# Order of values and scores on TensorE in a step of a software-pipelined cross attention

**Trace summary.** How to read it: one execution, slowest core, us unless ns; L and a number is a source line. 1 busy time by engine, 2 the same in 40 slices (tenths; PEclk the granted TensorE clock), 3 DMA queues, 4 the chain that set the end, 5 groups by cost and what they waited for, 6 DMA issues and landing times. The chain is left out here.

```text
span 5137.9 us, 164634 instructions
## 1 busy us (share of the span) xinstructions
PE 4291.9 (84%) x66734; PEld 2532.0 (49%) x66734; DVE 3840.2 (75%) x7190; ACT 3057.5 (60%) x6807; POOL 1918.8 (37%) x2298
## 2 busy tenths in 40 slices
PE   4769999999975758999999987687864999999997
PEld 3535555555533524555555543366542555555553
DVE  3878888888834867888988874343346888888985
ACT  1526777777742525777777773243432777777774
POOL 2233333333202226565655620000005565565650
PEclk6569999999986568999999998698976999999998
DMA  1224444444300213444444420255003344444431
GB/s 43 62 53 104 105 100 102 102 106 106 74 6 21 62 34 90 97 103 89 100 95 97 100 48 6 68 171 150 1 1 85 87 100 94 96 101 88 100 86 30
DMA packets 377238, 406.35 MB, mean 79 GB/s; under 512 B 111260, under 2 KB 293916, under 8 KB 376232
## 3 DMA queue, kind: packets, MB, share of 16 engines
q1 hardware_dynamic: 376488, 395.82, 33.6%
HBM read 131.28 MB, written 2.25 MB: 26 GB/s over the span
## 5 line engine op out<-in xcount | busy, mean ns | idle before, releaser
L1338 DVE TRANSPOSE_TENSOR_REDUCE cross_block_max<-cross_psum 128x25 f32<-128x800 f32 x2304 | 2268.5, 1005 | 397.2 <-PE cross_psum L1146 357.4
L1278 ACT ACTIVATE cross_prob<-cross_psum 128x400 f32<-128x400 f32 x4608 | 2065.4, 501 | 456.2 <-PE cross_psum L1190 285.4
L1202 PE MATMUL cross_psum<-cross_prob,cross_v_and_ones 128*32 128x200 f32 x18432 | 1278.7, 348 | 79.0 <-DVEq L552 68.1
L1146 PE MATMUL cross_psum<-cross_q_packed,cross_k_packed 64*128 64x100 bf16 x18432 | 828.0, 209 | 126.0 <-DVE cross_block_max L1338 116.8
L1146 PEld LDWEIGHTS cross_psum<-cross_q_packed,cross_k_packed 64*128 64x128 bf16 x18432 | 479.4, 95 | 918.1 <-DVE cross_block_max L1338 481.6
L1190 PE MATMUL cross_psum<-cross_q_packed,cross_k_packed 64*128 64x100 bf16 x18432 | 821.1, 206 | 53.1 <-ACT cross_prob L1278 33.8
L1092 POOL CAST cross_k_part<-cross_k_rest 128x512 bf16<-128x512 f32 x288 | 177.0, 615 | 1251.6 <-ACT cross_k_rest L1251 1251.6
L1190 PEld LDWEIGHTS cross_psum<-cross_q_packed,cross_k_packed 64*128 64x128 bf16 x18432 | 545.6, 94 | 172.2 <-ACT cross_prob L1278 79.4
L1202 PEld LDWEIGHTS cross_psum<-cross_prob,cross_v_and_ones 128*32 128x32 f32 x18432 | 367.1, 108 | 281.3 <-DVEq L552 77.6
L1169 PE MATMUL cross_psum<-cross_ctx_channels,cross_w 128*128 128x512 f32 x576 | 342.2, 679 | 37.1 <-DMA cross_ctx_channels<-in_ctx_t 25.6
L1094 POOL TENSOR_TENSOR cross_k_rest<-cross_k_rest,cross_k_part 128x512 f32<-128x512 f32 x288 | 333.9, 1159 | 53.9 <-POOL cross_k_part L1095 36.0
(11 more groups left out here) (210 smaller groups left out, 4920.5 us busy)
## 6 DMA issues: line engine op xcount, KB each, us to landing
cross_k_packed<-cross_k_part SPq DMA_DIRECT2D x576, 384.0 KB
cross_ctx_tokens<-in_ctx_n SPq DMA_DIRECT2D x64, 704.0 KB, 4.6
attend_ctx_channels<-in_ctx_t SPq DMA_DIRECT2D x32, 722.0 KB, 8.2
cross_ctx_channels<-in_ctx_t SPq DMA_DIRECT2D x32, 704.0 KB, 5.3
attend_ctx_tokens<-in_ctx_n SPq DMA_DIRECT2D x32, 665.5 KB
cross_q_packed<-cross_q_part SPq DMA_DIRECT2D x576, 25.0 KB
self_q_packed<-self_q_part SPq DMA_DIRECT2D x96, 100.0 KB
self_k_packed<-self_k_part SPq DMA_DIRECT2D x96, 100.0 KB
```

What stands on the lines that cost most here:

```text
L1146: mm = pe.matmul(flat[:, o:o + TOK], kx[rn][rows, pr, k0:k0 + P], qx[rn][rows, pr, :], start=True, stop=True, tile_position=(a * SLOT, 0))
L1202: mm = pe.matmul(ps[32 * j:32 * j + 32, SUM, half_ * 2 * TOK:(half_ + 1) * 2 * TOK], v[rv][:, c0:c0 + 32], prob[:, k % PROBS, :, j * TOK:( ...
L1278: act.activation(prob[:, k % PROBS, a, :], ps[:, bank_of("S", u, a, r), 0:GT], ACT.Exp, scale=ISQ).then_inc(prob_ready, 1)
L1338: dve.tensor_reduce(bmax[:, u, :], flat[:, base:base + 2 * GT].rearrange("p (k i) -> p k i", i=32), AX.X, ALU.max, apply_transpose=True).t ...
```

**Starting point.**

| | before |
|---|---|
| time, median of 3 runs | 5136.39 us (5135.99 to 5139.17) |
| the profiled execution's own time | 5139.64 us |
| its span in the trace | 5137.9 us |
| TensorE (PE) busy | 4291.9 us, 84% |
| VectorE (DVE) busy | 3840.2 us, 75% |
| ScalarE (ACT) busy | 3057.5 us, 60% |
| GpSimd (POOL) busy | 1918.8 us, 37% |
| mean granted TensorE clock | 0.89 |

**Task.**

```python
def mha(q, k, v):                       # q: 32 x 100 x 128, k and v: 32 x 1444 x 128
    qh, kh, vh = (split into 16 heads of 8 channels)
    scores = jnp.einsum('bqhd,bkhd->bhqk', qh, kh) / jnp.sqrt(8)
    attn = jax.nn.softmax(scores, axis=-1)
    return jnp.einsum('bhqk,bkhd->bqhd', attn, vh)
```

**Patch.** In the TensorE program of a round, the call of `scores(u)` moves from between `maxima(u)` and `values(...)` to behind `values(...)`. The other engines' programs, the buffers, the ring and all waits stay as they are.

```diff
                                 if nxt:
                                     maxima(u)
-                                if exists("S", u, b):
-                                    scores(u)
                                 us = (u - LATE) % NU
                                 if us < 2 and prev:
                                     values(b - 1, (r + 2) % 3, NU - 2 + us)
                                 elif us >= 2 and exists("S", u, b):
                                     bb, rv = (b, r) if u >= LATE else (b - 1, (r + 2) % 3)
                                     values(bb, rv, us - 2)
+                                if exists("S", u, b):
+                                    scores(u)
```

**Effect.** New time over old: 1.019, so slower.

| | before | after |
|---|---|---|
| time, median | 5137.78 us (4 runs, 5135.99 to 5139.96) | 5231.81 us (4 runs, 5223.73 to 5239.97) |
| ratio to before | | 1.019, 95% interval 1.0173 to 1.0207 |
| the profiled execution's own time | 5139.64 us | 5232.49 us |
| its span | 5137.9 us | 5230.6 us |
| PE / DVE / ACT busy | 4291.9 / 3840.2 / 3057.5 us | 4334.4 / 3850.6 / 3115.9 us |

The change made the kernel slower by 1.9% (1.7 to 2.1%), about 94 us. The instructions are the same in number (164634), the clock is the same; only distances between them differ.

The account below looks back on a forecast made before the run. The prediction took VectorE's reductions to bound plain steps and TensorE to bound steps with a projection or turn. It summed 5136 + 48 (second key projection) + 32 (context turns) = 5216 us, range 5155 to 5275 us.

Parts of the forecast that it names:

- Plain steps (without a projection or turn) do not move: In rows of plain steps: VectorE's pace, one reduction of 1.0 us each, holds, so the new order moves nothing.
- Where a projection or turn stands, TensorE sets the pace and its delays reach the end: In steps with a projection or turn: VectorE idles 357 us for TensorE's maxima, about 3.7 us in each of 96 rounds.
- The second key projection waits for the first exponential: At the second key projection: its bank is emptied about 0.5 us later in each of 96 rounds, 48 us.
- Context turns: In two stages, 64 rounds: later exponentials delay evictions, next turn about 0.35 us late, estimated 0.5 us a round, 32 us.
- The values' wait for the sums to be read: In step 10: this wait now holds the scores as well, but VectorE lags there, so priced at nothing.
- Faster because values fill the scores' wait for ScalarE's banks: On TensorE: values fill 33.8 us of idle time, giving about 5102 us; chance 0.09 of faster by over 0.2%.

**Why the prediction was right in direction and size, and wrong in one of its two causes.**

The prediction was 5216 us (5155 to 5275), slower; 5231.81 us was measured, 94 us more than before. The main cause: with the scores last in a step, TensorE makes one more change between products of different kinds (bf16 on 64 rows, fp32 on 32 columns or on the whole array) from the maxima of one step to those of the next wherever a projection or turn stands between them, 66.1 us by the traces (0.10 us in each of 642 steps). The second cause is a longer wait of the second key projection, with its own change of kind 36.1 us. All other steps gave back 10.8 us. That the sum came out near is partly luck: of its two terms, 48 and 32 us, one was too large and one did not come, and the largest one was not in it.

- **Plain steps (without a projection or turn) do not move, as they run at VectorE's pace: right that they do not move, wrong why.** In a row of them it was 1.04 us from maxima to maxima before and after. But where their input lay ready, VectorE's reductions started 0.90 to 0.94 us apart (four of them took 3.71 us at 1007.63). The pace is that of a loop between TensorE and ScalarE: 0.39 us from the scores to their first exponential, 0.50 us for it, 0.14 us to the next scores, and the order of scores and values does not change it. Some steps a little behind a projection even became shorter, such as step 3 to 4, from 1.15 to 1.03 us.
- **Where a projection or turn stands, TensorE sets the pace and its delays reach the end: right.** VectorE's idle time ahead of its reductions, ended by TensorE, grew from 357.4 to 445.7 us, 88 of the 94 us.
- **The second key projection waits for the first exponential, 0.5 us in 96 rounds, 48 us: right mechanism, size off.** The wait grew by 0.31 us, from 0.36 to 0.67 us after the turn of the maxima ahead of it. Another 0.10 us of the 0.41 us by which this step grew is the change of kind. The term came out too large because the exponentials were moved by the whole length of the values. Before, the exponentials began 0.56 us after their scores (1018.12 to 1018.68), held up behind the eviction of the first key projection (1018.09 to 1018.78); after, they began 0.40 us behind (1029.17 to 1029.57), so 0.16 us of the delay was there already. With the scores moved in this one step alone, the kernel took 5178.47 us, 1.0069 of before (1.0048 to 1.009).
- **Context turns (transposes on TensorE) wait for ScalarE to empty the bank of the turn before, its eviction, 0.35 us each with some catching up, 32 us: wrong.** This is the step that failed. The turns came 0.11 us later each, but TensorE's idle time for the evictions ahead of them was the same 5.7 us (5.1 and 0.6) in both traces. The prediction let the eviction start 1.18 us after the turn (0.2 us until the exponentials, then 1.0 us). It started 0.88 us after it (2353.28 to 2354.16), only 0.11 us later than before (2319.97 to 2320.74 is 0.77 us), and was over 0.16 us ahead of the next turn. The row was misread: ScalarE stood idle for 0.24 us ahead of the eviction at 2320.74, so the exponentials did not hold it; for the next eviction, at 2322.28, the trace names the turn (0.15 us). That idle time took up a part of the exponentials' delay.
- **Missing from the sum: the change of kind.** The sum took every group of products at a fixed length. In the traces it depends on what follows: a group of eight bf16 score products takes 0.18 to 0.19 us when the next group is of the same kind (maxima and scores) and does not wait, and 0.27 to 0.29 us when values, a turn or a projection follow. Before, a step with a key projection ran projection, maxima, scores, values in 1.06 + 0.19 + 0.27 + 0.48 = 2.00 us, with maxima and scores as neighbours. After, it ran projection, maxima, values, scores in 1.06 + 0.28 + 0.48 + 0.29 = 2.11 us, with no two neighbours of one kind. In a row of plain steps the order before has the maxima next to the scores as well, but there the scores wait for ScalarE in either order and stand 0.28 us behind the maxima, so nothing is lost. By size this missing term, 66.1 us, more than made up for the one that failed, 32 us.
- **The values' wait for the sums to be read, priced at nothing: small.** TensorE's idle time for it rose from 68.1 to 73.7 us. The step in which it falls, 10 to 11, took 0.08 us longer in the two stages that turn the context, about 5 us in all.
- **Faster because values fill the scores' wait for ScalarE's banks, about 5102 us: did not come.** TensorE's idle time for that was 33.8 us before and 36.9 us after: values and maxima stand between two groups of scores in either order, and the loop of 1.04 us from scores to scores is the same.

That the neighbours matter, and not the place of the scores behind the values, was shown from both sides. With the scores behind the values but the maxima ahead of the projections, so that scores and maxima are neighbours again, the projection's step was back at 2.00 us and the kernel took 5161.29 us (ratio 1.0038, 1.0024 to 1.0052), with 0.13 us of the key projection's wait left. With the old order of scores and values but a projection between maxima and scores, that step took 2.11 us and the kernel 5201.83 us, part of which is another wait, of the scores for ScalarE.

Whether it is the tiling of the array or the number format that costs is not fully separated, as the score products differ from the others in both. One distance speaks for the tiling: at the end of a stage, where values follow values, they started 0.36 us apart in 12 of 18 places (in the kernel before and in the one with the scores moved in a single step; the other six took 0.69 or 0.70 us), while a key projection followed 0.48 us after values, both in fp32, on 32 columns and on the whole array. The Trainium skill, page "TensorEngine Tiling (Array Packing)", section "Tiling Modes", says under its key properties that changing the tiling mode drains TensorE. The traces agree, with about 0.1 us for each change (0.28 instead of 0.19 us behind score products, 0.48 instead of 0.36 us behind values), though none of them shows the draining itself.

The run in which only steps without a projection behind them had their scores last was meant as a control and is none: it took 5293.45 us, because where the order turns round inside a round of steps, two groups of scores stand almost side by side and the second waits 0.50 us for the first's exponential.

**What to carry to other kernels.**

In a step that mixes products of several tilings, count the changes between them around the whole cycle, across the border to the next step, in steps with extra work as in plain ones: here each extra change cost about 0.1 us wherever TensorE set the pace. Before taking the busiest engine for the one that sets the pace, look for a loop through two engines: here the reductions could start 0.90 to 0.94 us apart, and the 1.04 us of a step came from scores, exponential and bank. When an order is changed, list for each PSUM bank the group that empties it, and take the new distance from the trace with the evictions that already stand ahead of it, not from the length of what was moved. Turn an order round in all steps or in none, or price the borders where the two orders meet.

**What the runs showed of the hardware that was not expected.**

The distance from one group of TensorE products to the next depends on the next one's kind: bf16 score products on 64-row tiles 0.18 to 0.19 us ahead of others of their kind that do not wait, and 0.27 to 0.29 us ahead of fp32 products on other tilings; values on 32-column tiles 0.36 us at the least ahead of values and 0.48 us ahead of anything else. The profile's page counts none of this as idle time; it shows only in distances from start to start.

VectorE's reductions, each recorded with about 1.0 us, started 0.90 to 0.94 us apart where their input lay ready (four in 3.71 us from the first start to the last end), so the recorded length is not the least distance between two of them.
